# Spectral modes kept as two planes, with the second half of the mixed rows written by GpSimd, six mixed tiles, and row copies on two engines

### What is the reference?

```python
def _spectral_conv(x, w1, w2):
    xf = jnp.fft.rfft2(x).reshape(Bb, G, WID, Hh, Wf)
    w1c = w1[..., 0] + 1j * w1[..., 1]
    w2c = w2[..., 0] + 1j * w2[..., 1]
    lo = jnp.einsum('bgixy,gioxy->bgoxy', xf[:, :, :, :M1, :M2], w1c)
    hi = jnp.einsum('bgixy,gioxy->bgoxy', xf[:, :, :, Hh - M1:, :M2], w2c)
    ...
    return jnp.fft.irfft2(out_ft.reshape(Bb, G * WID, Hh, Wf), s=(Hh, Ww))
...
for i in range(4):
    h1 = _spectral_conv(h, sp_w1[i], sp_w2[i])
    h2 = _gconv1x1(h, w_w[i], w_b[i])
    h = h1 + h2
    if i < 3:
        h = _gswish(h, betas[i])
```

### Which lines change?

The modes are stored as two planes. Each chunk's real and imaginary parts are loaded once, to partitions 0 to 39, and GpSimd writes partitions 64 to 103 from them: minus the imaginary part, and the real part. The weights are loaded in two halves to match. fno_om has six tiles instead of four. Of the copies of each inverse-row tile, ScalarE keeps the first half and VectorE takes the second, ahead of its column spectra. The large minus tile and GpSimd's negation of it are gone.

```diff
-XB, OB = 5, 4
+XB, OB = 5, 6
...
-        both, minus = (ph.sb(n, [4 * NX, 20, 2, SB]) for n in ("both", "minus"))
+        both = ph.sb("both", [4 * NX, 20, 2, SB])
...
                 def load_weights(c):
                     if c >= XB:
                         sp.wait_ge(mix_done, (c - XB + 1) * XC)
-                    sp.dma_start(wt[0:2 * CH, c % XB, :, :], k["mix_w"][c // (2 * CHUNKS), c % CHUNKS]).then_inc(wt_in[c % XB], 16)
+                    for half in range(2):
+                        sp.dma_start(wt[64 * half:64 * half + CH, c % XB, :, :], k["mix_w"][c // (2 * CHUNKS), c % CHUNKS, CH * half:CH * half + CH]).then_inc(wt_in[c % XB], 16)
...
                     x, f = c % CHUNKS * XC, c // CHUNKS % 2 * FH
-                    for half in range(2):
-                        for ri in range(2):
-                            sp.dma_start(xm[half * CH:half * CH + CH, c % XB, :, ri, :],
-                                         modes[1 - half + ri, x:x + XC, :, f:f + FH].rearrange("x c f -> c x f")).then_inc(x_in[c % XB], 16)
+                    for ri in range(2):
+                        sp.dma_start(xm[0:CH, c % XB, :, ri, :], modes[ri, x:x + XC, :, f:f + FH].rearrange("x c f -> c x f")).then_inc(x_in[c % XB], 16)

                 def store_modes(pair):
                     sp.wait_ge(d_out, 2 * (pair + 1) * NH)
-                    sp.wait_ge(m_out, 2 * (pair + 1))
...
-                        sp.dma_start(modes[1:3, :, i2:CH:2, f].rearrange("k x c f -> (k x) c f"),
+                        sp.dma_start(modes[:, :, i2:CH:2, f].rearrange("k x c f -> (k x) c f"),
                                      both[48 * i2:48 * i2 + 48, :, :, :].rearrange("p c u f -> p c (u f)")).then_inc(both_out, 16)
-                        sp.dma_start(modes[0, :, i2:CH:2, f],
-                                     minus[48 * i2 + NX:48 * i2 + 48, :, :, :].rearrange("p c u f -> p c (u f)")).then_inc(both_out, 16)
...
+                def turn_modes(c):
+                    x = xm[:, c % XB, :, :, :]
+                    if c % CHUNKS == 0 and c // CHUNKS:
+                        pool.wait_ge(fill_pool, (c // CHUNKS + 1) // 2)
+                    pool.wait_ge(x_in[c % XB], 32 * (c // XB + 1))
+                    nc.gpsimd.tensor_scalar(x[64:64 + CH, :, 0, :], x[0:CH, :, 1, :], -1.0, None, ALU.mult).then_inc(x_full, 1)
+                    nc.gpsimd.tensor_copy(x[64:64 + CH, :, 1, :], x[0:CH, :, 0, :]).then_inc(x_full, 1)
...
-                    pool.wait_ge(d_out, (n + 1) * NH)
-                    if n % 2 == 0 and n:
-                        pool.wait_ge(both_out, 64 * (n // 2))
-                    nc.gpsimd.tensor_scalar(minus[:, :, n % 2, :], both[:, :, n % 2, :], -1.0, None, ALU.mult).then_inc(m_out, 1)
+                    if n % 4 == 1:
+                        for c in range((n // 4 - 1) * CHUNKS if n > 4 else 0, n // 4 * CHUNKS):
+                            turn_modes(c)
...
                             pe.wait_ge(j_out, m + 1)
+                            pe.wait_ge(j_out_v, m + 1)
...
-                        pe.wait_ge(wt_in[c % XB], 16 * (c // XB + 1))
-                        pe.wait_ge(x_in[c % XB], 64 * (c // XB + 1))
+                        pe.wait_ge(wt_in[c % XB], 32 * (c // XB + 1))
+                        pe.wait_ge(x_full, 2 * (c + 1))
...
-                        for at, row, first, n in PLACES[t]:
+                        for at, row, first, n in PLACES[t][0:len(PLACES[t]) // 2]:
                             op = nc.scalar.activation(cols[0:SB, 0:COLS].rearrange("p (h a c) -> p h a c", a=2, c=CH)[:, :, :, at:at + n],
...
+                def cols_out(u):
+                    for t in range(NJ):
+                        dve.wait_ge(j_done, u * NJ + t + 1)
...
+                        for at, row, first, n in PLACES[t][len(PLACES[t]) // 2:]:
+                            op = nc.vector.tensor_copy(cols[0:SB, 0:COLS].rearrange("p (h a c) -> p h a c", a=2, c=CH)[:, :, :, at:at + n],
+                                                       pj[row:row + SB, pj_at["rows", u * NJ + t] % 2, :].rearrange("p (c a h) -> p h a c", a=2, h=H)[:, :, :, first:first + n])
+                        op.then_inc(j_out_v, 1)
...
+                    if UNITS <= n + 1 < ALL:
+                        cols_out(n + 1 - UNITS)
                     for t in range(NW):
                         column_spectra(n, t)
...
-    "modes": [3, NX, CH, B * KY],
+    "modes": [2, NX, CH, B * KY],
```

More of the change, by code:

```diff
@@ L1232, in spectral_layers @@
             ph.sem(n) for n in ("tables", "iw_in", "set_up", "beta_in", "step", "scaled", "fill_pool", "fill_act"))
-        (z_done, a_out, turned, act_stored, w_done, c_out, h_done, d_out, m_out, both_out, coef_in, j_done, j_out) = (ph.sem(n) for n in (
-            "z_done", "a_out", "turned", "act_stored", "w_done", "c_out", "h_done", "d_out", "m_out", "both_out", "coef_in", "j_done", "j_out"))
+        (z_done, a_out, turned, act_stored, w_done, c_out, h_done, d_out, both_out, coef_in, j_done, j_out) = (ph.sem(n) for n in (
+            "z_done", "a_out", "turned", "act_stored", "w_done", "c_out", "h_done", "d_out", "both_out", "coef_in", "j_done", "j_out"))
         wt_in, x_in = ([ph.sem(f"{n}{b}") for b in range(XB)] for n in ("wt_in", "x_in"))
         stored = [ph.sem(f"stored{b}") for b in range(OB)]
+        x_full, j_out_v = ph.sem("x_full"), ph.sem("j_out_v")
         mix_done, out_v, out_s = ph.sem("mix_done"), ph.sem("out_v"), ph.sem("out_s")
@@ L1309, in first_modes @@
                 def first_modes(q):
-                    sp.wait_ge(both_out, 128 * (q + 1))
+                    sp.wait_ge(both_out, 64 * (q + 1))
                     for c in range(XB):
@@ L1385, in _ @@
                     if u == UNITS - 1:
+                        pool.wait_ge(x_full, 2 * CHUNKS * (n // 4))
                         pool.wait_ge(scaled, LAYERS)
@@ L1389, in _ @@
                         nc.gpsimd.tensor_copy(cols[:, 0:COLS // 2].rearrange("p (h c) -> p h c", c=CS), wide(wsm[:, layer, :], H // 2, 1)).then_inc(fill_pool, 1)
-                    pool.wait_ge(d_out, (n + 1) * NH)
-                    if n % 2 == 0 and n:
-                        pool.wait_ge(both_out, 64 * (n // 2))
-                    nc.gpsimd.tensor_scalar(minus[:, :, n % 2, :], both[:, :, n % 2, :], -1.0, None, ALU.mult).then_inc(m_out, 1)
+                    if n % 4 == 1:
+                        for c in range((n // 4 - 1) * CHUNKS if n > 4 else 0, n // 4 * CHUNKS):
+                            turn_modes(c)
+                for c in range((SIDES - 1) * CHUNKS, SIDES * CHUNKS):
+                    turn_modes(c)
             @block.tensor
@@ L1416, in pointwise @@
                             pe.wait_ge(j_out, (n - UNITS + 1) * NJ)
+                            pe.wait_ge(j_out_v, (n - UNITS + 1) * NJ)
                             if u == 0:
@@ L1579, in _ @@
                 nc.vector.memset(cols[:, COLS:COLS + 16], 0.0).then_inc(set_up, 1)
-                nc.vector.memset(wt[64:128, :, :, :], 0.0).then_inc(mix_blank, 1)
-                nc.vector.memset(xm[64:128, :, :, :, :], 0.0).then_inc(mix_blank, 1)
+                nc.vector.memset(wt[:, :, :, :], 0.0).then_inc(mix_blank, 1)
+                nc.vector.memset(xm[:, :, :, :, :], 0.0).then_inc(mix_blank, 1)
                 nc.vector.memset(om[:, :, :, :], 0.0).then_inc(om_blank, 1)
@@ L1620, in turn @@
                     turn_block(nc, chan, form_in, n % 2, e * TR, e % 4).then_inc(turned, 1)
+                def cols_out(u):
+                    for t in range(NJ):
+                        dve.wait_ge(j_done, u * NJ + t + 1)
+                        if t == 0:
+                            dve.wait_ge(z_done, (u + UNITS) * NZ)
+                            if u % UNITS == 0:
+                                dve.wait_ge(fill_act, u // UNITS + 1)
+                                dve.wait_ge(fill_pool, u // UNITS + 1)
+                        for at, row, first, n in PLACES[t][len(PLACES[t]) // 2:]:
+                            op = nc.vector.tensor_copy(cols[0:SB, 0:COLS].rearrange("p (h a c) -> p h a c", a=2, c=CH)[:, :, :, at:at + n],
+                                                       pj[row:row + SB, pj_at["rows", u * NJ + t] % 2, :].rearrange("p (c a h) -> p h a c", a=2, h=H)[:, :, :, first:first + n])
+                        op.then_inc(j_out_v, 1)
                 def column_spectra(n, t):
@@ L1633, in row_spectra @@
                         if t == 0 and n % 2 == 0 and n:
-                            dve.wait_ge(both_out, 64 * (n // 2))
+                            dve.wait_ge(both_out, 32 * (n // 2))
                         nc.vector.tensor_copy(both[:, 10 * t:10 * t + 10, n % 2, :], pw[0:4 * NX, t, 0:480].rearrange("p (c f) -> p c f", f=SB)).then_inc(d_out, 1)
```

### What does the profiler show before the change?

One profiled execution on the slowest core, in us unless ns is written; L12 is line 12 of the kernel. 1 busy time (PEld: TensorE's weight loads), 2 busy tenths in 40 slices (PEclk: granted clock), 3 DMA queues, 4 the chain that ended last, 5 costly groups with the idle time before them and its releaser, 6 DMA issues. The chain is left out here.

```text
span 3362.6 us, 46970 instructions
## 1 busy us (share of the span) xinstructions
PE 2772.0 (82%) x18152; PEld 2160.5 (64%) x18152; DVE 1927.8 (57%) x2488; ACT 1445.5 (43%) x2493; POOL 796.7 (24%) x721
## 2 busy tenths in 40 slices
PE   0699996869657598979989998999987589999658
PEld 0244443436445497868888888888886578888435
DVE  5988876735535532234545555454554289999643
ACT  1777775632123122233434343433433266676322
POOL 2988601322214110000000000010000044545310
PEclk9999998979878796787979899897989599999879
DMA  8300005669533365597787889697887645442234
GB/s 201 78 17 8 24 0 146 183 149 196 140 92 86 66 135 137 143 220 192 194 211 184 198 207 223 189 218 186 226 195 193 148 67 89 79 75 50 64 91 96
DMA packets 308798, 453.79 MB, mean 135 GB/s; under 512 B 136630, under 2 KB 255030, under 8 KB 283214
## 3 DMA queue, kind: packets, MB, share of 16 engines
q1 hardware_dynamic: 290823, 414.55, 52.7%
q10 hardware_dynamic: 17280, 31.46, 2.8%
q0 software_dynamic: 496, 5.01, 0.4%
HBM read 277.03 MB, written 172.28 MB: 134 GB/s over the span
## 5 line engine op out<-in xcount | busy, mean ns | idle before, releaser
L1509 ACT ACTIVATE fno_act<-fno_pz 128x320 f32<-128x320 f32 x512 | 225.2, 441 | 729.6 <-PE fno_pz L1427 729.3
L1183 DVE STREAM_TRANSPOSE spec_chan<-spec_form_in 128x1024 f32<-128x1024 f32 x256 | 497.0, 1953 | 17.1 <-DMA spec_form_in<-table_iw_t 17.1
L1427 PE MATMUL fno_pz<-spec_cols,spec_chan 128*128 128x96 f32 x3072 | 416.6, 292 | 0.0
L1393 POOL TENSOR_SCALAR fno_minus<-fno_both 96x960 f32<-96x960 f32 x32 | 83.4, 2606 | 1348.1 <-DVE fno_both L1635 1348.1
L1427 PEld LDWEIGHTS fno_pz<-spec_cols,spec_chan 128*128 128x128 f32 x3072 | 388.8, 204 | 18.6 <-issue 10.8
L1478 PE MATMUL fno_pj<-fno_xm,fno_wt 128*40 128x32 f32 x4608 | 269.2, 228 | 101.7 <-DVE fno_om L1651 79.9
L1457 PE MATMUL fno_pw<-fno_fw,fno_act 128*128 128x96 f32 x2560 | 318.5, 286 | 31.3 <-DVE fno_wfreq L1628 27.1
L1457 PEld LDWEIGHTS fno_pw<-fno_fw,fno_act 128*128 128x128 f32 x2560 | 309.1, 201 | 40.2 <-DVE fno_wfreq L1628 32.7
L1628 DVE COPY fno_wfreq<-fno_pw 128x240 f32<-128x240 f32 x256 | 97.0, 395 | 407.0 <-PE fno_pw L1457 404.6
L1478 PEld LDWEIGHTS fno_pj<-fno_xm,fno_wt 128*40 128x40 f32 x4608 | 247.6, 148 | 124.0 <-issue 114.4
L1767 POOL TENSOR_TENSOR head_hact_lo<-head_hact,head_hact_hi 128x512 fp32r<-128x512 f32 x128 | 236.7, 1854 | 332.9 <-DVE head_hact_hi L1913 332.9
(11 more groups left out here) (197 smaller groups left out, 4881.1 us busy)
## 6 DMA issues: line engine op xcount, KB each, us to landing
scratch_form<-fno_act SPq DMA_DIRECT2D x32, 2560.0 KB, 10.3
spec_form_in<-scratch_form SPq DMA_DIRECT2D x64, 1024.0 KB
scratch_mixed<-fno_om ACTq DMA_DIRECT2D x192, 160.0 KB
fno_wt<-table_mix_w SPq DMA_DIRECT2D x96, 300.0 KB, 12.2
fno_xm<-scratch_modes SPq DMA_DIRECT2D x384, 60.0 KB
fno_coef<-scratch_mixed SPq DMA_DIRECT2D x48, 480.0 KB, 7.6
nca_raw<-scratch_xnp SPq DMA_DIRECT2D x66, 329.7 KB
spec_form_in<-scratch_form SPq DMA_DIRECT2D x32, 512.0 KB
```

Source lines behind the costliest of these rows:

```text
L1183: return nc.vector.transpose(chan[:, to * TR * PIX:(to + 1) * TR * PIX].rearrange("p (h q w) -> p h q w", h=TR, q=4), src)
L1427: mm = nc.tensor.matmul(pz[:, t % 4, m * 96:(m + 1) * 96], left, cols[:, h * CS:h * CS + 96] if layer else wz[:, :], start=m == 0, stop=Tr ...
L1509: nc.scalar.activation(act_b[:, :, 4 * t:4 * t + 4], z, ACT.Silu if n >= UNITS else ACT.Copy).then_inc(a_out, 1)
```

### What were the times without the change?

| what | value |
|---|---|
| three timed executions | 3370.37, 3367.88, 3389.70 us (median 3370.37) |
| profiled execution, its own time | 3364.67 us |
| its span | 3362.6 us |
| TensorE matmuls (PE) busy | 2772.0 us, 82% |
| VectorE (DVE) busy | 1927.8 us, 57% |
| ScalarE (ACT) busy | 1445.5 us, 43% |
| GpSimd (POOL) busy | 796.7 us, 24% |
| GpSimd's negation into fno_minus (L1393) | 32 of 96x960 f32, mean 2606 ns, 83.4 us |
| idle of TensorE before mixes, ended by VectorE's writes to fno_om | 29 times, 79.9 us |
| DMA moved | 453.79 MB in 308798 packets |

### What happened to the run time?

The changed kernel takes 3227.03 us (median of four, 3207.10 to 3234.67) against 3372.51 us for the kernel before. The profiled execution took 3222.33 us, its span is 3220.5 us.

A forecast was written before the change was run, and what follows sets the result against it. TensorE was taken to bound the four spectral layers, waiting on output tiles. Savings of 55 + 20 + 15 + 3 = 93 us, cut to 85 as stalls tend to move, gave 3285 us, range 3235 to 3335.

The forecast's parts named there:

- The ring's 55 us of waiting: Mixes in the spectral layers: six output tiles instead of four take 55 of TensorE's 79.9 us idle for fno_om away.
- the stores' bytes might be the true limit: Stores of mixed tiles: DMA engines full in some stretches, share 1.00, so part of the 79.9 us idle stays.
- Stalls cost twice ... I expect 15 us back: Matmuls behind TensorE's stalls: after 6.10 us they take 1.78 instead of 1.14 us, granted clock 0.66; 15 us back.
- The row copies' 20 us: Ahead of the inverse rows: two engines on the row copies take 20 of TensorE's 28.7 us idle away.
- The 3 us at the start of the last mixes: Ahead of the last side's mixes: negation and a third of the store go, two GpSimd passes come; 3 us saved.
- The route to a slower time: Modes reach TensorE through GpSimd: if its two passes exceed 4 us of a chunk, 3400 us; chance of slower 0.05.

### Why the time fell by more than was predicted

The prediction was that TensorE bounds the spectral layers, that it stands still because the ring of four mixed tiles waits for its stores, and that six tiles would take 55 us of that away, row copies on two engines 20 us, the lost clock would give back 15 us and the start of the last mixes 3 us: 93, cut to 85. It came to 145 us, below the range.

- **What caused it.** The larger ring. With six tiles alone the kernel took 3273.2 us against 3373.5, ratio 0.970, which is 100 of the 145 us. The row copies on two engines are some 37 us: with them back on one engine the changed kernel took 3264.5 instead of 3227.0 (49 us if the ratios to the kernel before are compared, 0.970 and 0.955). The two planes alone gave 23 us (3350.7 against 3373.5), and beside the ring nothing that can be told from noise (ratio 0.9697 with them, 0.9699 without).
- **The ring's 55 us of waiting: right, and to the last digit by luck.** The 55 was a share taken off by judgement. TensorE's idle put down to the mixed tiles fell from 79.9 to 25.0 us, 54.9 less. The mean of 2.8 us a wait, which the prediction set against the 4.3 us gained, hides that six waits of 5.9 to 6.7 us made up 37.5 of the 79.9 us; of these about 6 us are left. That the stores' bytes might be the true limit, and the stall merely move, did not come true.
- **The step that failed: "Stalls cost twice ... I expect 15 us back".** The mechanism was right, the size was not. Over the same work, some 9,140 matmuls, the time went from 1060 to 920 us: 53 us of it idle and 87 us busy time of the same matmuls, with the granted clock up from 0.89 to 0.99. Over the whole program it is 68 us of idle, where the prediction's terms for waiting add up to 78, and 74 us of clock, where it had 15. The profile before had the size in it: after one stall of 6.1 us the clock stood at 0.50 from the 1912th to the 1938th microsecond with hardly any further idle, at 3.7 us for a mix and its pointwise tile instead of 2.13.

```profile
1915.00:1935.00 20.00, 20.00 (x168) 18.82 (x169) 4.85 (x12) 7.04 (x17) 0.00 (x0) 0.50 0.39 119
```

  There are six such stretches of 26 to 37 us in the 1060, one behind each of the six long waits, and 87 us over six is 14.5 us each. The 15 us are thus the price of one stall, put down for all of them. Another way to see the size ahead, as an estimate: 976.9 us of busy time at a mean clock of 0.89 would be about 870 at full clock, so some 105 us were to be had.
- **Why the clock loss is so large in this place.** Where the stall falls matters more than its length. Ten stalls of 4.0 us in units without mixes, 39.5 us in all, cost 49 us. Ten stalls in units that mix, 6.8 to 15.4 us each and 120.6 in all, cost 245. In that last run an idle of 19.2 us outside the mixes was followed by 7 us at the low level, one of 6.8 us between mixes by 36 us and one of 15.2 us by 37, though TensorE was busy throughout. The six long waits for the ring all fall between mixes. Once low, the clock stayed at 1.2 GHz, level 0.50, until the mixes of the unit had ended, in every unit of the eight traces in which mixes and pointwise tiles alternate; among the last side's mixes, which follow each other without pointwise tiles, it came back in three of the eight traces. What in the mixes holds it down was not tried. In the Trainium skill, TensorE: Matmul & The Clock Gate, section What's actually happening, the rule is that "the default state is throttled, and activity releases the throttle". The stretch behind the column transforms agrees with it; that between mixes does not, if being busy is the activity, as TensorE was busy 17.00 of 17.00 us at 0.50.
- **The row copies' 20 us: too much for the waiting, too little in all.** The idle before the inverse rows fell by 12.9 us from the kernel before, and by 22 us from the kernel with one engine. But their matmuls also went from 308 to 283 ns each, 21 us over 960 of them. That is the clock term again: an inverse-row matmul takes 273 ns at full clock and 421 at the low level (medians), and with one engine waits of 1.3 to 2.4 us ahead of the inverse rows were followed by up to 10 us at the low level.
- **The 3 us at the start of the last mixes: missed.** The wait is 21.1 us, before 21.5. The negation's 2.6 us are gone, but the store with a third fewer bytes did not get shorter: from its issue to the first loads it took 15.7 us (14.9 before), and from there to the first matmul 4.6 us (3.2), with GpSimd's passes in between. Not priced at all: the idle among these last mixes, 9.5 us less.
- **The route to a slower time: did not come.** GpSimd's two passes take 1.58 us of a chunk in the last side and 1.71 us in the mean over all 96 chunks, where 2.1 were estimated and 4.3 were there.

### What carries over to other kernels?

A stall of TensorE is to be priced with the low clock behind it: compare the granted clock over equal work, not the idle time alone, and count every low stretch in the trace. If TensorE keeps dropping to the lower level inside a loop of small matmuls, a buffer or two more for the slow store at its end can be worth twice the idle that is seen: here two tiles more gave 100 us, with 48 us less of idle put down to the ring. Bytes saved on the queues mattered little here once the ring was longer.

### What did the runs show of the hardware?

- After a stall of 15.2 us the clock stayed at 0.50 for 37 us, and after one of 6.8 us for 36, while TensorE alternated mixes (weights 128x40, 32 columns moved) and pointwise tiles (128x128, 96 columns) without a gap. The same alternation, when not interrupted, runs at 1.00 for whole units, as in the changed kernel's 0.99 over 920 us. In these runs both levels held themselves there.
- After an idle of 19.2 us ahead of column transforms (128x128, 96 columns) the clock was back at 1.00 within about 7 us, and after stalls of 4.0 us ahead of pointwise tiles alone within 4 to 7.
- GpSimd's copy of 40x384 elements to other partitions took 0.50 us, its multiplication by -1 over as many 1.16 us (means over 96: 0.50 and 1.21).
